# Attention and ternary layer on 8 cores: the row maxima sent to all partitions by DMA, later folds, an input tile ahead of the second weight block, and the last strip's end in quarters

**Trace summary.** The page is one execution under the profiler, slowest core; times in us unless marked ns, Lnnn a source line. Parts: engine busy times, 40 slices in busy tenths (PEclk is TensorE's granted clock), DMA queues, the critical chain, the costliest instruction groups (busy, mean ns, idle before and its releaser), DMA issues.

```text
span 942.3 us, 15067 instructions; the slowest of 8 cores (937.3 to 942.3 us)
## 1 busy us (share of the span) xinstructions
PE 918.7 (97%) x4569; PEld 449.1 (48%) x4635; DVE 567.6 (60%) x909; ACT 311.3 (33%) x477; POOL 286.7 (30%) x306
## 2 busy tenths in 40 slices
PE   7999999999999998989999999999999999999998
PEld 6754444444444445434444444444444444444443
DVE  6676686979785676555545545546456466456433
ACT  4645554343433344333133133133133132132110
POOL 5111131313132222541232333334334344244220
PEclk9999999999999999989999999999999999999999
DMA  8599998999787559999979989999988978987332
GB/s 268 207 242 212 258 303 225 292 218 278 171 210 176 159 150 266 267 266 226 243 209 233 225 221 231 187 261 218 237 224 233 249 196 236 235 204 198 103 81 75
DMA packets 254478, 204.78 MB, mean 217 GB/s; under 512 B 161984, under 2 KB 225856, under 8 KB 252352
## 3 DMA queue, kind: packets, MB, share of 16 engines
q1 hardware_dynamic: 183328, 109.44, 50.4%
q10 hardware_dynamic: 60032, 58.72, 23.9%
q0 software_dynamic: 11040, 35.66, 11.0%
HBM read 111.22 MB, written 53.48 MB: 175 GB/s over the span
## 4 chain that ended last, share of the span: by engine, by line
PE 89%; DMA 5%; SPq 3%; issue 2%; DVE 1%; ACT 1%; DVEq 0%; ACTq 0%
PE pb L1153 44%; PE pb L994 21%; PE pb L1065 11%; PE pb L977 11%; DMA eB<-escr 3%; SPq L361 1%; DMA xe<-x 1%; DMA ln1T<-lnb 1%; SPq L1232 1%; PE pb L1050 0%; PE pb L1041 0%; PE pb L955 0%; DVE lnb L471 0%; DVE ln L694 0%; ACT fT L792 0%
## 5 line engine op out<-in xcount | busy, mean ns | idle before, releaser
L1153 PE MATMUL pb<-f,pTa 128*128 128x512 bf16 x999 | 229.9, 382 | 1.9 <-ACT er L814 0.7
L994 PE MATMUL pb<-fT 128*128 128x512 bf16 (+3 forms) x1152 | 231.0, 361 | 0.3 <-ACT fT L792 0.3
L1153 PE MATMUL pb<-f,pTb 128*128 128x512 bf16 x1005 | 227.1, 379 | 1.0
L994 PEld LDWEIGHTS pb<-fT 128*128 128x128 bf16 x1152 | 110.2, 98 | 116.8 <-issue 0.5
L671 DVE SCALAR_TENSOR_TENSOR o<-pb,st,xres 128x512 f32<-128x512 f32 x64 | 48.1, 751 | 190.2 <-PE pb L1153 179.9
L1153 PEld LDWEIGHTS pb<-f,pTa 128*128 128x128 bf16 x1024 | 100.8, 100 | 117.8 <-issue 3.8
L1153 PEld LDWEIGHTS pb<-f,pTb 128*128 128x128 bf16 x1024 | 100.3, 99 | 117.1
L393 POOL DMA_DIRECT2D escr<-er x128 | 70.1, 549 | 230.9 <-ACT er L814 160.1
L1065 PE MATMUL pb<-wqT,ln2T 128*128 128x512 bf16 x502 | 114.7, 379 | 0.5
L977 PE MATMUL pb<-ln1T,WT 128*128 128x512 bf16 (+1 forms) x628 | 111.9, 335 | 2.3 <-DMA ln1T<-lnb 0.7
L419 POOL TENSOR_TENSOR acc<-pTb 128x1792 f32<-128x1792 bf16 (+7 forms) x15 | 50.7, 3382 | 194.9 <-ACT pTb L855 191.4
(11 more groups left out here) (85 smaller groups left out, 530.8 us busy)
## 6 DMA issues: line engine op xcount, KB each, us to landing
escr<-er POOLq DMA_DIRECT2D x105, 256.0 KB, 5.4
out<-outb SPq DMA_DIRECT2D x31, 512.0 KB, 5.6
xres<-x SPq DMA_DIRECT2D x30, 512.0 KB, 8.2
xb<-x SPq DMA_DIRECT2D x27, 512.0 KB, 5.8
fst<-ft SPq DMA_DIRECT2D x16, 512.0 KB, 6.2
wst<-wt SPq DMA_DIRECT2D x8, 512.0 KB, 12.7
escr<-eB POOLq DMA_DIRECT2D x15, 256.0 KB, 2.4
eB<-escr ACTq DMA_DIRECT2D x2, 1856.0 KB, 22.3
```

The lines of the kernel that those rows point to most:

```text
L994: inst = eng.matmul(bk[:, 0:n].rearrange("p (a x) -> p a x", x=P), fT4[:, I, h, :], fT4[:, 4 * cc:4 * cc + n // P, h, :], start=(h == 0), ...
L1153: inst = eng.matmul(bank[2 * (t % 2) + nb][:, :], pT[t % 2][:, j * P:(j + 1) * P], f_sb[:, j * D + nb * 512:j * D + (nb + 1) * 512], start ...
```

**Timings so far.**

| | us |
|---|---|
| median of 3 runs (lowest to highest) | 943.85 (942.66 to 944.77) |
| the profiled execution's own time | 944.22 |
| its span on the slowest core (all cores: 937.3 to 942.3) | 942.3 |
| TensorE matmuls busy | 918.7 (97%) |
| VectorE busy | 567.6 (60%) |
| ScalarE busy | 311.3 (33%) |
| GpSimd busy | 286.7 (30%) |

**Task.**

```python
# per sequence: x is [4096, 1024] float32
n = layernorm(x)
f = n @ W.T + b
e = f @ f.T + clip(abs(i - j), 0, 10) * 0.01
x = x + softmax(e, axis=-1) @ f
q = clip(round(weight / scale), -1, 1)      # scale = max(mean(abs(weight)), 1e-5)
x = x + layernorm(x) @ (q * scale).T
```

**Patch.** The negated maxima are stored by ScalarE's queue to a small DRAM tensor `nmscr` in nine pieces (`store_max`), and each strip's 128 maxima are loaded back to all 128 partitions by GpSimd's queue (`load_max`) into one of three `mrow` buffers; `spread_negm`, `negm_rows` and `copy_row` go. The two last folds move from positions 2 and 6 of the first strip to 10 and 15, and the first strip waits for two score copies fewer. At the start, x tiles 2 and 3 are loaded ahead of the second weight block, and the first projections are reordered to suit. The last half of the last strip's second layer is computed, added and stored in two quarters. The loads of the second weight for its mean are tied to other score groups. The diff leaves out declarations of tensors and semaphores.

```diff
...
 UNITS_OF = [[0, 1], [2, 3]] + [[c + 2] for c in range(2, NCH)]
 
-PSEQ = [(0, 0), (0, 1), (0, 2), (0, 3), (1, 0), (1, 1), (1, 2), (1, 3)]
-PSEQ += [(u, h) for h in range(4, NH) for u in (0, 1)]
+PSEQ = [(0, 0), (0, 1), (1, 0), (1, 1)]
+PSEQ += [(u, h) for h in range(2, NH) for u in (0, 1)]
 PSEQ += [(u, h) for u in range(2, len(UNITS)) for h in range(NH)]
 PIDX = {g: i for i, g in enumerate(PSEQ)}
...
 F_AT = {c: spread(list(F_DMA[c]), c) for c in F_DMA}
 F_AT[7] = {(31, 0): range(24, 32)}
-ABS_AT = {2: spread([0, 1, 2], 2), 3: spread([3, 4, 5, 6, 7], 3)}
+ABS_AT = {2: spread([0, 1, 2], 2), 3: {score_groups(3)[i]: [3 + j] for j, i in enumerate((1, 4, 7, 10, 12))}}
 SCALE_AT = score_groups(4)[0]
 TOTAL_AT = score_groups(4)[2]
...
                         "(j p) x -> p j x", p=P)).then_inc(d_col[k], 16)
 
+        def load_max(eng, t):
+
+            I = ORD[t]
+            eng.wait_ge(d_nm[ng_no(I) - 2], 16)
+            if t >= 4:
+                eng.wait_ge(v_sub, t - 3)
+            eng.dma_start(mrow[t % 3][:, :],
+                          nm_d[I:I + 1, :].partition_broadcast(P)).then_inc(
+                              d_mr[t % 3], 16)
+
 
         def gpsimd_program(eng):
...
                 eng.dma_start(xres[t][:, :],
                               x_d[I * P:(I + 1) * P, :]).then_inc(d_rs0[t], 16)
+            for t in range(1, 4):
+                load_max(eng, t)
 
             adds = 0
...
                 src = pT[t % 2][:, (I + 1) * P:S]
                 eng.wait_ge(a_col, t)
+                if t + 3 < NST:
+                    load_max(eng, t + 3)
                 if t == 1:
                     for i in newest(N_SC - 1):
...
                 neg_max(a, b)
 
-            def spread_negm(t):
-                I = ORD[t]
-                eng.wait_ge(v_ng, ng_no(I))
-                if t > 2:
-                    eng.wait_ge(p_mr, t - 2)
-                eng.tensor_scalar(spr[t % 2][:, :], idf[:, :], 0.0,
-                                  negm[:, I:I + 1], ALU.mult,
-                                  ALU.add).then_inc(v_tmp, 1)
-
-            def copy_row(t):
-                eng.wait_ge(p_mr, t)
-                eng.tensor_copy(mrow[:, :], MB[:, 0:P]).then_inc(v_mc, 1)
-
             def sub(t):
                 I = ORD[t]
                 n = LAST - I
                 dst = eB[t % 3][:, (I + 1) * P:S].rearrange(
                     "p (j x) -> p j x", x=P)
-                eng.wait_ge(v_mc, t)
                 eng.wait_ge(d_col[t % 3], col_no(t))
-                mbv = mrow[:, :].unsqueeze(1).broadcast_to([P, n, P])
+                eng.wait_ge(d_mr[t % 3], col_no(t))
+                mbv = mrow[t % 3].unsqueeze(1).broadcast_to([P, n, P])
                 eng.tensor_tensor(dst, dst, mbv, ALU.add).then_inc(v_sub, 1)
...
                 if g == (28, 1):
                     fold(1, 30, 31)
-                    spread_negm(1)
                 if I == 28 and cc >= 2:
                     fold(cc, 4 * cc - 8, 4 * cc - 4)
             fold(8, 24, 28)
             fold(9, 28, 30)
-            spread_negm(2)
 
             def rl(t):
...
 
             rl(0)
-            copy_row(1)
             sub(1)
-            spread_negm(3)
-            copy_row(2)
             out1_half(0, 0)
             ln2_stats(0, 0)
...
                 ln2_stats(t - 1, 1)
                 if t + 2 < NST:
-                    copy_row(t + 2)
                     sub(t + 2)
                 ln2_apply(t - 1)
...
                     final(t - 2, 0)
                     final(t - 2, 1)
-                if t + 3 < NST:
-                    spread_negm(t + 3)
             out1_half(LAST, 1)
             ln2_stats(LAST, 1)
             final(LAST - 2, 0)
             ln2_apply(LAST)
             final(LAST - 2, 1)
-            for t in (LAST - 1, LAST):
-                final(t, 0)
-                final(t, 1)
+            final(LAST - 1, 0)
+            final(LAST - 1, 1)
+            final(LAST, 0)
+            for q in range(2):
+                c0 = 512 + q * 256
+                eng.wait_ge(p_ff, half_no(LAST, 1) + q)
+                eng.scalar_tensor_tensor(
+                    outb[LAST % 2][:, c0:c0 + 256],
+                    bank[5 if q else 3][:, 0:256], col(SCALE),
+                    out1[LAST % 3][:, c0:c0 + 256], ALU.mult,
+                    ALU.add).then_inc(v_fin, 1)
 
...
                                bias=col(ZERO), scale=1.0).then_inc(a_col, 1)
 
+            def store_max(k, a, b):
+
+                eng.wait_ge(v_ng, k + 1)
+                eng.dma_start(nm_d[a:b, :].rearrange("i p -> p i"),
+                              negm[:, a:b], allow_slow_non_contiguous=True
+                              ).then_inc(d_nm[k - 1], 16)
+
             eng.wait_ge(v_const, 3)
             rstd(0)
...
             project(0, 0)
             rstd(2)
-            project(0, 1)
             rstd(3)
             pack_out("x", 2)
-            project(0, 2)
             pack_out("x", 3)
-            project(0, 3)
-            for h in range(4):
-                project(1, h)
-            for h in range(4, NH):
+            project(0, 1)
+            project(1, 0)
+            project(1, 1)
+            for h in range(2, NH):
                 project(0, h)
                 if h == 6:
...
                         if g == (28, 1):
                             exp_row(0)
+                        if g == (28, 3):
+                            store_max(1, 30, 31)
+                        if g[0] == 28 and g[1] >= 3:
+                            j = g[1] - 1
+                            store_max(j, 4 * j - 8, 4 * j - 4)
                         if g == (28, 5):
                             exp_row(1)
             exp_col(1)
             for k in range(4):
                 p_pack_out(k)
+            store_max(7, 20, 24)
+            store_max(8, 24, 28)
+            store_max(9, 28, 30)
             for t in range(NST):
                 if 2 <= t + 1 < NST:
...
                         inst.then_inc(p_pk, 1)
 
-            def negm_rows(t):
-                eng.wait_ge(v_tmp, t)
-                if t == 1:
-                    eng.wait_ge(v_fold, 8)
-                else:
-                    eng.wait_ge(v_mc, t - 1)
-                eng.transpose(MB[:, 0:P], spr[t % 2][:, :],
-                              idf[:, :]).then_inc(p_mr, 1)
-
             def lsum(t):
                 eng.wait_ge(g_sum, t)
...
                     else:
                         eng.wait_ge(v_fin, half_no(t - 1, nb))
+                    if (t, nb) == (LAST, 1):
+                        break
                     for c in range(NH):
                         inst = eng.matmul(
...
                             inst.then_inc(p_ff, 1)
 
+            def second_last():
+
+                for q in range(2):
+                    for c in range(NH):
+                        inst = eng.matmul(
+                            bank[5 if q else 3][:, 0:256],
+                            ln2T[LAST % 2][:, c * P:(c + 1) * P],
+                            wqT[:, c * D + 512 + q * 256:
+                                c * D + 768 + q * 256],
+                            start=(c == 0), stop=(c == NH - 1))
+                        if c == NH - 1:
+                            inst.then_inc(p_ff, 1)
+
             eng.wait_ge(v_id, 1)
             warm(20)
...
             warm(4)
             project(0, 0)
+            pack("x", 2)
+            pack("x", 3)
             project(0, 1)
-            pack("x", 2)
-            project(0, 2)
-            pack("x", 3)
-            project(0, 3)
-            for h in range(4):
-                project(1, h)
-            for h in range(4, NH):
+            project(1, 0)
+            project(1, 1)
+            for h in range(2, NH):
                 project(0, h)
                 project(1, h)
...
                         eng.wait_ge(v_o1, half_no(t - 2, nb))
                     elif t == 0 and nb == 0:
-                        eng.wait_ge(a_er, N_SC)
+                        eng.wait_ge(a_er, N_SC - 2)
                         eng.wait_ge(d_f, 16 * N_FDMA)
                     if nb == 0 and t >= 1:
                         eng.wait_ge(a_col, t)
                     for pos, j in enumerate(order):
                         if t == 0:
-                            if (nb, pos) == (0, 2):
+                            if (nb, pos) == (0, 10):
                                 fold(8, 24, 28, (28, 6))
-                            if (nb, pos) == (0, 6):
+                            if (nb, pos) == (0, 15):
                                 fold(9, 28, 30, (29, 7))
-                            if (nb, pos) == (0, 16):
-                                negm_rows(1)
-                            if (nb, pos) == (1, 4):
-                                negm_rows(2)
                         elif (nb, pos) == (0, 6):
-                            if t + 2 < NST:
-                                negm_rows(t + 2)
                             lsum(t)
```

(37 more changed lines are left out.)

**Outcome.** The kernel now needs 7.5% more time.

The changed kernel takes 1016.01 us (median of 4 runs, 1010.36 to 1098.27) against 943.25 us before (median of 4, 941.2 to 944.77). The ratio is 1.0754, 95% interval 1.0711 to 1.0797: about 71 us slower. The prediction was 937.0 us, with a range of 932 to 945.

A forecast was written before the change was run, and what follows sets the result against it. TensorE, busy 97% of the span, was taken as the bound; 3.4 (transposes) + 2.4 (folds) + 0.4 (end) + 0.5 (start) = 6.7 us off 943.85, strip 1 and 2 waits cancelling, gave 937.0 us, range 932 to 945.

The forecast's parts named there:

- 4 to 8 us of TensorE waiting at strips 1 and 2: Strips 1 and 2: new GpSimd wait for stored maxima, row-sum wait and part clock loss; 4 to 8 us, cancelling today's loss.
- The strongest way to the other side: Strip 1: 4-byte stores crawl behind 2 MB loads, TensorE stands 15 to 20 us, about 950 us; slower by over 0.2%: 0.13.
- The loads of the maxima: Strip 2: GpSimd issues a load ahead of its additions, so the row-sum wait stays; no separate size for the loads.
- 31 transposes, later folds, start and end: Whole kernel: TensorE work and waits removed, 3.4 + 2.4 + 0.5 + 0.4 us, 6.7 us in sum.
- 4.5 us of waiting and 2.6 us of clock at strip 2: Strip 2, kernel before: TensorE waited 4.5 us for spread maxima, then lost about 2.6 us at granted clock 0.53.
- The start, 0.5 us: Early on: x ahead of the second weight block shortens a TensorE idle stretch; 0.5 us, estimated by eye.
- The end in quarters, 0.4 us: Last half strip: quarters let the last addition and store start on half the data; 0.4 us, estimated by eye.

**Why the prediction was wrong.**

The main cause of the slowdown of about 71 us is the way in which the negated maxima are stored to DRAM: nine stores that turn columns into rows by writing 3968 pieces of 4 bytes, while the score tiles are still being stored and the first strips, 2 MB each, loaded. They hold up everybody's transfers. With these nine stores added to the kernel before, read by nobody, it went from 942.5 to 1000.0 us, ratio 1.061; with the same bytes stored as 31 whole rows in the changed kernel the time fell from 1016.01 to 970.71 us. While they run (350 to 376 us), a 3.3 KB packet of GpSimd's queue takes 0.53 us where it took 0.16 us, and all queues together move 88 GB/s where they moved 256. Why 4-byte pieces do this isn't shown.

The points of the prediction one by one:

- *The stores cost a wait on GpSimd only, and 4 to 8 us of TensorE waiting at strips 1 and 2 would replace as much waiting of before, so that both cancel.* This is the step that failed. The prediction took the pieces for a slow transfer that one engine waits for, and asked how long they take among the 2 MB loads. The measured harm went the other way, from the pieces to the loads and stores around them: a store of scores landed after 25.56 us, the first transposed strip made TensorE wait 12.25 us, the first load of maxima landed 39 us after its issue and so TensorE stood 32.9 us in strip 0, and 14.8 us at the row sum of strip 1. The wait in strip 0 was not in the sum at all.
- *The strongest way to the other side: the 4-byte stores crawl behind the big loads, 15 to 20 us at strip 1, about 950 us.* It had the right suspect, and the wait of 14.8 us at strip 1 came nearly as it says; but that is a fifth of the loss, and the harm that the pieces do to the other transfers is not in it.
- *The loads of the maxima were given no price* but their issue on GpSimd. With the maxima stored as whole rows and the loads kept the kernel took 970.71 us, with neither stores nor loads 947.96: 23 us for loads, their waits and the row stores together. With whole-row stores, and loads that VectorE doesn't wait for, it took 952.97, 968.52, 969.20 and 978.03 us. In the execution of 952.97 us a wait of 10.8 to 12.2 us in strip 0, which every core had with VectorE's wait, is gone; what made the other three longer no trace shows. So how the 23 us divide between the wait and the traffic stays open.
- *31 transposes, later folds, start and end are worth 6.7 us.* Without stores and loads of maxima all this together gave 1.0038 (1.0001 to 1.0076) of the time before, so none of it reached the end; the median core took 938.2 us, where it was 938.6. TensorE's wait behind the folds did shrink, from 2.4 us to 1.1. But TensorE, having come sooner to strip 2, waited 5.1 us on the slowest core for GpSimd's additions, which ended at 402.3 us where it had been 401.1. Then it waited 8.0 us for the transposed `ln2T`: issued at 401.22 us (400.89 before) and needed at about 411, it landed 17.6 us after its issue, where it had been 11.1. With 11.1 us the wait would have been some 1.2 us (an estimate: 401.22 + 11.1 - 411.07). Five of the eight cores waited 4.0 to 8.0 us for it and took 944.1 to 946.7 us; the three others took 931.4 to 936.3. What makes this transfer late is not settled.
- *4.5 us of waiting and 2.6 us of clock at strip 2 as part of the time before.* These rows were those of the slowest core. Six of the other seven cores waited 1.1 us for GpSimd there and the seventh 2.5, and only one waited for VectorE's tile, 0.9 us; so on the slowest of the eight cores a change can win there about the 2 to 5 us between that core's 942.3 us and the others' 937.3 to 940.1.
- *The start, 0.5 us.* Next to nothing: TensorE begins the projection at 65.6 us 0.1 us sooner. The rows of before and after at that point are:

```profile
65.63 4.69 PE L977 MATMUL pb<-ln1T,WT 128*128 128x512 bf16 x21 [0.73 <-DMA ln1T<-lnb]
```

```profile
65.53 4.70 PE L993 MATMUL pb<-ln1T,WT 128*128 128x512 bf16 x21
```

- *The end in quarters, 0.4 us.* It brought about that, 0.6 us. From the end of the last matmul to the end of the span it was 942.3 - 939.0 = 3.3 us, and is 1010.0 - 1007.3 = 2.7 us, each on one core.

**What to carry to other kernels.**

Price a transfer by its pieces and by who shares the engines with it, and not only by its bytes or by who waits for it: 15.5 KB in 4-byte pieces, off every engine's path, cost 54 us in the changed kernel and 57.5 in the one before. Turning the column into a row on the chip, as the kernel before does, costs TensorE about 0.11 us a strip and no transfer. Storing whole rows is far cheaper than storing pieces, but with the loads it still left 1.0285 of the time before. And a gain ahead of a wait reaches the end only if the next thing waited for also moves: in the kernel without stores and loads it went into waits for GpSimd and for one transfer.

**What the runs showed of the hardware.**

- 4-byte pieces stored to DRAM slow the packets of other queues: a piece itself took 0.08 us, while a 3.3 KB packet of GpSimd's queue went from 0.16 to 0.53 us, with 16-byte pieces to 0.59 us, and with whole rows of 512 bytes stayed at 0.17 us. The Trainium skill ("DMA: Bandwidth & Descriptors", Rules for kernel authors) says that a transfer whose last dimension isn't contiguous becomes one descriptor per element. The trace agrees: ScalarE's queue carried 64144 packets after and 60032 before, 4112 more, where the pieces of 4 bytes are 3968.
- The cost didn't fall as fast as the number of pieces: a quarter of them, four times as large and into a contiguous target, kept about 20 of 44 us above whole rows.
- A load of one 512-byte row to 128 partitions (64 KB in all) takes about 9 us to land in the middle of the strips. 31 of them, 2 MB beside 205 MB, together with the nine stores in whole rows and the waits for both, cost 23 us on the slowest core (970.71 against 947.96 us).
- The granted clock fell to between 0.50 and 0.60, the lower of the two levels (1.2 of 2.4 GHz) for most of the stretch, for 6 to 8 us behind waits of 12, 33 and 15 us, and to 0.53 behind one of 4.5 us in the kernel before.
